# Whole fp32 products for the first two units, one load queue at the head, and three chunks bank by bank at the tail of a split-fp32 contraction

## The edit

Chunks 0 and 1, columns 0 to 511 (units 0 and 1), are multiplied as whole fp32 (`w_raw` with `z`), one product for each half of the output instead of three, and are not split. At the head the first weights are issued on SyncE's queue, behind the first quarters of x0 and x, instead of on ScalarE's queue. At the end the last three chunks are multiplied bank by bank instead of the last one, nine matmuls to a bank, and the last bank is cut into two parts of 256 columns, of which one is done as the sixth part and the other as the last. The counts that the engines wait for are shifted by the two units that are no longer rounded.

```diff
 PAIR = 2
 PAIRS = CHUNKS // PAIR
+WHOLE = PAIR
 FIRST_PIECE_DONE = 4 * PIECE
 WARM_UP = 16
+LAST_CHUNKS = 3
 def steps_done(g, j):
     return len(UNITS) + (g - 1) * CHUNKS + j + 1
+def rounds_done(g, j):
+    return steps_done(g, j) - WHOLE
...
     wl_ready = nc.alloc_semaphore("wl_ready")
     chunk_multiplied = nc.alloc_semaphore("chunk_multiplied")
-    bank_done = nc.alloc_semaphore("bank_done")
-    act_bank_copied = nc.alloc_semaphore("act_bank_copied")
-    dve_bank_copied = nc.alloc_semaphore("dve_bank_copied")
+    part_done = nc.alloc_semaphore("part_done")
+    act_part_copied = nc.alloc_semaphore("act_part_copied")
+    dve_part_copied = nc.alloc_semaphore("dve_part_copied")
     out_stored = nc.alloc_semaphore("out_stored")
...
-        banks = [(h, n) for n in range(BLOCKS) for h in range(HALVES)]
-        act_banks = range(0, len(banks), 2)
-        dve_banks = range(1, len(banks), 2)
+        MIDDLE = BATCH - NB // 2
+        parts = [(0, 0, NB), (1, 0, NB), (0, NB, 2 * NB), (1, NB, 2 * NB), (0, 2 * NB, 3 * NB),
+                 (1, 3 * NB, MIDDLE), (1, 2 * NB, 3 * NB), (0, 3 * NB, BATCH), (1, MIDDLE, BATCH)]
+        act_parts = range(0, len(parts), 2)
+        dve_parts = range(1, len(parts), 2)
+        EARLY_PART = 5
         def load_unit(queue, to, quarters, halves, u):
...
                     load_unit(sync, x0_rot[:, 0, first:last], x0_quarters, x0_halves, u)
                 load_unit(sync, x_rot[:, j, first:last], x_quarters, x_halves, u)
+                if u == 0:
+                    load_first_w(sync, 0)
                 if u == 2:
                     load_first_w(sync, 1)
...
             sync.dma_start(bias[:], bias_cols[:, :]).then_inc(bias_loaded, DMA)
+            sync.wait_ge(chunk_multiplied, WHOLE)
             def load_group(g):
...
-            for copied, i in enumerate(dve_banks):
-                h, n = banks[i]
-                sync.wait_ge(dve_bank_copied, copied + 1)
-                sync.dma_start(out_t[h, :, cols(n)], out_sb[:, h, cols(n)]).then_inc(out_stored, DMA)
-            sync.wait_ge(out_stored, DMA * len(banks))
+            for copied, i in enumerate(dve_parts):
+                h, first, last = parts[i]
+                sync.wait_ge(dve_part_copied, copied + 1)
+                sync.dma_start(out_t[h, :, first:last], out_sb[:, h, first:last]).then_inc(out_stored, DMA)
+            sync.wait_ge(out_stored, DMA * len(parts))
         @block.scalar
...
                 nc.scalar.copy(zh[:, j % RING, first:last], z[:, j % RING, first:last]).then_inc(zh_ready, 1)
-            load_first_w(act, 0)
             round_pair(0)
-            for u in range(len(UNITS)):
+            for u in range(WHOLE, len(UNITS)):
                 round_unit(u)
                 if u == 2:
...
             act.wait_ge(bias_loaded, DMA)
-            for copied, i in enumerate(act_banks):
-                h, n = banks[i]
-                act.wait_ge(bank_done, i + 1)
-                nc.scalar.activation(out_sb[:, h, cols(n)], acc[:, h, cols(n)], ACT.Identity,
-                                     bias=bias[:, h:h + 1]).then_inc(act_bank_copied, 1)
-                act.wait_ge(act_bank_copied, copied + 1)
-                act.dma_start(out_t[h, :, cols(n)], out_sb[:, h, cols(n)]).then_inc(out_stored, DMA)
+            for copied, i in enumerate(act_parts):
+                h, first, last = parts[i]
+                act.wait_ge(part_done, i + 1)
+                nc.scalar.activation(out_sb[:, h, first:last], acc[:, h, first:last], ACT.Identity,
+                                     bias=bias[:, h:h + 1]).then_inc(act_part_copied, 1)
+                act.wait_ge(act_part_copied, copied + 1)
+                act.dma_start(out_t[h, :, first:last], out_sb[:, h, first:last]).then_inc(out_stored, DMA)
         @block.vector
...
-                dve.wait_ge(zl_ready, steps_done(g, j - RING))
+                dve.wait_ge(zl_ready, rounds_done(g, j - RING))
                 nc.vector.tensor_tensor(z[:, j % RING, :], x0_rot[:, slot, :], x_rot[:, j, :],
                                         ALU.mult).then_inc(z_ready, 1)
             def z_rest(g, j):
-                dve.wait_ge(zh_ready, steps_done(g, j))
+                dve.wait_ge(zh_ready, rounds_done(g, j))
                 dve.wait_ge(chunk_multiplied, steps_done(g, j - RING))
...
                 dve.wait_ge(unit_loaded[u], DMA * unit_loads[u])
                 if slot_free(u):
-                    dve.wait_ge(zl_ready, slot_free(u))
+                    if u < 2 * PIECE + WHOLE:
+                        dve.wait_ge(chunk_multiplied, u - 2 * PIECE + 1)
+                    dve.wait_ge(zl_ready, slot_free(u) - WHOLE)
                 nc.vector.tensor_tensor(z[:, j % RING, first:last], x0_rot[:, 0, first:last],
                                         x_rot[:, j, first:last], ALU.mult).then_inc(z_ready, 1)
                 j, first, last = UNITS[u]
-                dve.wait_ge(zh_ready, u + 1)
+                dve.wait_ge(zh_ready, u + 1 - WHOLE)
                 if slot_free(u):
                     dve.wait_ge(chunk_multiplied, slot_free(u))
...
-            pair_rest(0)
             unit_product(0)
             unit_product(1)
             unit_product(2)
-            unit_rest(0)
-            unit_rest(1)
+            pair_rest(0)
             unit_product(3)
             pair_rest(1)
             unit_product(4)
+            unit_rest(2)
             unit_product(5)
-            unit_rest(2)
+            unit_rest(3)
             unit_product(6)
-            unit_rest(3)
+            unit_rest(4)
             unit_product(7)
-            unit_rest(4)
             unit_product(8)
             unit_rest(5)
...
             dve.wait_ge(bias_loaded, DMA)
-            for i in dve_banks:
-                h, n = banks[i]
-                dve.wait_ge(bank_done, i + 1)
-                nc.vector.tensor_scalar(out_sb[:, h, cols(n)], acc[:, h, cols(n)], bias[:, h:h + 1], None,
-                                        ALU.add).then_inc(dve_bank_copied, 1)
+            for i in dve_parts:
+                h, first, last = parts[i]
+                dve.wait_ge(part_done, i + 1)
+                nc.vector.tensor_scalar(out_sb[:, h, first:last], acc[:, h, first:last], bias[:, h:h + 1], None,
+                                        ALU.add).then_inc(dve_part_copied, 1)
         @block.tensor
...
-                pe.wait_ge(zh_ready, count)
+                pe.wait_ge(zh_ready, count - WHOLE)
                 for n in blocks:
                     product(wl, zh, j, 0, n, start=start)
...
                     product(wh, zh, j, 1, n)
-                pe.wait_ge(zl_ready, count)
+                pe.wait_ge(zl_ready, count - WHOLE)
                 for h in (1, 0):
                     for n in blocks:
...
                 return done
+            def whole(u):
+                pe.wait_ge(z_ready, u + 1)
+                if u == 0:
+                    pe.wait_ge(first_w_loaded[0], DMA)
+                unit_pass(w_raw, z, u, start=(UNITS[u][0] == 0)).then_inc(chunk_multiplied, 1)
             def high_wh(u):
-                pe.wait_ge(zh_ready, u + 1)
-                if u in (0, 2, 2 * PIECE, 2 * PIECE + 2):
+                pe.wait_ge(zh_ready, u + 1 - WHOLE)
+                if u in (2, PIECE, 2 * PIECE, 2 * PIECE + 2):
                     pe.wait_ge(wh_ready, UNITS[u][0] // PAIR + 1)
                 unit_pass(wh, zh, u, start=(UNITS[u][0] == 0))
             def high_wl(u):
-                if u in (0, 2, 2 * PIECE, 2 * PIECE + 2):
+                if u in (2, PIECE, 2 * PIECE, 2 * PIECE + 2):
                     pe.wait_ge(wl_ready, UNITS[u][0] // PAIR + 1)
                 unit_pass(wl, zh, u)
             def low(u):
-                pe.wait_ge(zl_ready, u + 1)
+                pe.wait_ge(zl_ready, u + 1 - WHOLE)
                 unit_pass(wh, zl, u).then_inc(chunk_multiplied, 1)
-            high_wh(0)
-            high_wl(0)
-            high_wh(1)
-            high_wl(1)
-            low(0)
+            whole(0)
+            whole(1)
             high_wh(2)
-            low(1)
             high_wl(2)
             high_wh(3)
...
                 for j in range(CHUNKS):
                     chunk(g + 1, j)
-            for j in range(CHUNKS - 1):
+            for j in range(CHUNKS - LAST_CHUNKS):
                 chunk(GROUPS - 1, j)
-            pe.wait_ge(zl_ready, steps_done(GROUPS - 1, CHUNKS - 1))
-            for h, n in banks:
-                product(wh, zh, CHUNKS - 1, h, n)
-                product(wl, zh, CHUNKS - 1, h, n)
-                product(wh, zl, CHUNKS - 1, h, n, stop=True).then_inc(bank_done, 1)
+            def last_product(w, zz, j, part, stop=False):
+                h, first, last = part
+                wj = w[:, j // PIECE, j % PIECE, h * P:(h + 1) * P]
+                return nc.tensor.matmul(acc[:, h, first:last], wj, zz[:, j % RING, first:last], start=False,
```

(10 more changed lines are left out.)

## The computation

```python
B, FIELD, H_PREV, H_NEXT = (2048, 128, 128, 256)   # sizes of this case
def _L0_rec_ref(x0, x, W, b):
    outer = x0[:, :, None] * x[:, None, :]
    out = jnp.einsum('bfp,ofp->bo', outer, W) + b
    return out[:, :, None]
```

## Where the time went without the edit

| | |
|---|---|
| time, median of 3 runs | 711.26 us (710.45 to 711.83) |
| profiled execution, its own time | 710.42 us |
| its span | 708.4 us |
| TensorE matmuls (PE) busy | 702.8 us, 99% |
| TensorE weight loads (PEld) busy | 578.4 us, 82% |
| VectorE (DVE) busy | 612.2 us, 86% |
| ScalarE (ACT) busy | 282.1 us, 40% |
| granted TensorE clock, mean over the span | 0.998 of full speed |

### One profiled run, no edit

One profiled execution on the slowest core, in us unless ns is written; L12 is line 12 of the kernel. 1 busy time (PEld: TensorE's weight loads), 2 busy tenths in 40 slices (PEclk: granted clock), 3 DMA queues, 4 the chain that ended last, 5 costly groups with the idle time before them and its releaser, 6 DMA issues.

```text
span 708.4 us, 7757 instructions
## 1 busy us (share of the span) xinstructions
PE 702.8 (99%) x3088; PEld 578.4 (82%) x3088; DVE 612.2 (86%) x319; ACT 282.1 (40%) x179; POOL 0.2 (0%) x4
## 2 busy tenths in 40 slices
PE   9999999999999999999999999999999999999997
PEld 6888888888888888888888888888888888888886
DVE  7999999989888888888988889888888988888851
ACT  5444444334433343344334433443334334433421
POOL 0000000000000000000000000000000000000000
PEclk9999999999999999999999999999999999999999
DMA  9920202021020200202002010020101201000003
GB/s 344 367 90 30 90 13 77 30 76 43 30 89 0 89 30 30 89 0 89 30 30 89 25 64 30 30 89 30 59 30 36 83 30 62 27 30 0 1 1 118
DMA packets 11672, 44.16 MB, mean 62 GB/s; under 512 B 1424, under 2 KB 1424, under 8 KB 9744
## 3 DMA queue, kind: packets, MB, share of 16 engines
q1 hardware_dynamic: 10944, 42.74, 16.9%
q10 hardware_dynamic: 720, 1.31, 0.6%
HBM read 41.94 MB, written 2.10 MB: 62 GB/s over the span
## 4 chain that ended last, share of the span: by engine, by line
PE 99%; DVE 0%; issue 0%
PE acc L392 98%; PE acc L425 1%; DVE x_rot L384 0%; DVE zeros L269 0%
## 5 line engine op out<-in xcount | busy, mean ns | idle before, releaser
L204 ACT CAST zh<-z 128x2048 fp32r<-128x2048 f32 x120 | 229.9, 1916 | 381.7 <-PE acc L392 348.8
L283 DVE TENSOR_TENSOR zl<-z,zh 128x2048 fp32r<-128x2048 f32 x120 | 274.7, 2289 | 72.5 <-ACT zh L204 72.5
L392 PE MATMUL acc<-zh,wh 128*128 128x512 f32 x1024 | 275.6, 389 | 0.0
L392 PE MATMUL acc<-zh,wl 128*128 128x512 f32 x1024 | 275.3, 389 | 0.0
L275 DVE TENSOR_TENSOR z<-x_rot 128x2048 f32<-128x2048 f32 x120 | 274.1, 2284 | 0.0
L392 PE MATMUL acc<-zl,wh 128*128 128x512 f32 x1024 | 255.8, 389 | 0.0
L392 PEld LDWEIGHTS acc<-zh,wl 128*128 128x128 f32 x1024 | 192.3, 188 | 40.0
L392 PEld LDWEIGHTS acc<-zh,wh 128*128 128x128 f32 x1024 | 191.9, 188 | 40.4 <-ACT zh L232 0.6
L392 PEld LDWEIGHTS acc<-zl,wh 128*128 128x128 f32 x1024 | 192.1, 188 | 40.0 <-DVE zl L301 0.2
L307 DVE TENSOR_TENSOR wl<-w_raw,wh 128x1024 fp32r<-128x1024 f32 (+1 forms) x34 | 39.3, 1156 | 3.9 <-ACT wh L195 3.9
L195 ACT CAST wh<-w_raw 128x1024 fp32r<-128x1024 f32 (+1 forms) x34 | 33.8, 995 | 2.0 <-DMA w_raw<-w_first 2.0
(11 more groups left out here) (2 smaller groups left out, 0.2 us busy)
## 6 DMA issues: line engine op xcount, KB each, us to landing
x_rot<-x_rows SPq DMA_DIRECT2D x15, 1024.0 KB, 4.8
w_raw<-w_pieces SPq DMA_DIRECT2D x30, 512.0 KB, 3.3
x_rot<-x_halves SPq DMA_DIRECT2D x13, 512.0 KB, 11.7
x_rot<-x_quarters SPq DMA_DIRECT2D x10, 256.0 KB, 4.9
out_t<-x_rot ACTq DMA_DIRECT2D x4, 256.0 KB, 3.0
out_t<-x_rot SPq DMA_DIRECT2D x4, 256.0 KB, 3.1
w_raw<-w_first SPq DMA_DIRECT2D x3, 256.0 KB, 5.9
w_raw<-w_first ACTq DMA_DIRECT2D x1, 256.0 KB, 3.7
```

The source lines that it names most:

```text
L204: nc.scalar.copy(zh[:, j % RING, :], z[:, j % RING, :]).then_inc(zh_ready, 1)
L283: nc.vector.tensor_tensor(zl[:, j % RING, :], z[:, j % RING, :], zh[:, j % RING, :].bitcast(f32), ALU.subtract).then_inc(zl_ready, 1)
L392: return nc.tensor.matmul(acc[:, h, cols(n)], wj, zz[:, j % RING, cols(n)], start=start, stop=stop)
```

## Expected

TensorE was taken to bound the kernel from first to last product. The head losing about 0.2 us and the tail gaining about 0.9 gave -0.7 us from 711.26, so 710.5 us, between 709.3 and 712.0.

## Timing with the edit

The edit hardly moved the run time (-0.17%).

| | before | after |
|---|---|---|
| time, median of 11 runs each | 710.45 us (710.14 to 711.83) | 709.27 us (708.85 to 709.85) |
| ratio, 95% interval | | 0.9983 (0.9975 to 0.9991) |
| profiled execution, its own time | 710.42 us | 709.14 us |
| its span | 708.4 us | 707.3 us |

The change is 1.2 us faster (710.45 x 0.0017), with an interval of 0.6 to 1.8 us. That is small against the span, but clear of the noise. The 11 runs of the kernel before hold the three from which the 711.26 us came.

A forecast was written before the change was run, and what follows sets the result against it.

The forecast's parts named there:

- TensorE is full, so only start, work and tail count: Whole kernel: TensorE sets the time from first to last product; 3072 products take 696.69 us, weight-load waits only 1.0.
- the tail: After the last product: copy 0.75 to 0.45 us, store 3.1 to 2.3, narrow matmuls cost 0.2; gains about 0.9 us.
- the narrow matmuls: End of kernel: 18 matmuls of 256 columns may not hide behind their weight loads; 0.2 us allowed.
- the head loses what it gains: Start of kernel: earlier start and fewer waits against dearer whole fp32 matmuls; loses about 0.2 us.
- whole products: Head: four whole fp32 matmuls, taken as 3.6 us, replace twelve products of 2.7 us; 0.9 us more.
- vanished waits: Head: most other waits, about 0.5 us, should vanish, as VectorE forms two rests less and TensorE is longer busy.
- the bound on the start: Head: matmuls of zeros last until 7.35 us unchanged, so the first product comes forward by 0.2 us at most.
- the start of the sum: Time of the kernel before, median 711.26 us of three runs, from which the forecast subtracted 0.7 us.
- No measurable change: Verdict on the whole kernel's time: the sum of -0.7 us counts as same, chance 0.73.
- the strongest rival: Head: first products no longer wait for a rounding and a rest; alone about 1 us less; no chance given.

## Afterwards

### Why the prediction was right in its parts and wrong in its time

**The cause.** The whole gain lies in the end of the kernel. With the new end alone and the old head the kernel took 709.32 us, with the new head alone and the old end 710.57; the change as a whole 709.27, the kernel before 710.45. What follows the last product shrank from 4.36 us to 3.01, for two reasons, of which the second works only with the first. In the kernel before, a bank of 256 KB was finished every 0.68 us, which is 385 GB/s, while the eight stores, 2.10 MB, moved in about 6.4 us, which is 330 GB/s; the median store landed 3.1 us after its issue. With nine matmuls to a bank instead of three, one comes every 2.04 us, finds nothing ahead of it and lands in 2.5 us: that spacing alone, with eight whole banks, left 3.74 us behind the last product. (Its time, 710.16 us, is by itself not clear of the noise; the landing times are.) Cutting the last bank in two then takes the last copy from 0.75 to 0.47 us and the last store to 128 KB, which lands in 2.1: 3.01 us. The cut without the spacing gave nothing: 710.80 us, 4.44 us behind the last product, its 128 KB store landing after 3.4.

**Right: TensorE is full, so only start, work and tail count.** The prediction took TensorE as busy from its first product to its last, and looked only at the two ends and at the added work. In the changed kernel the last product indeed moved by only 0.25 us, with the new head alone by 0.46.

**Right in sign and mechanism, mis-sized: the tail.** It was to gain 1.1 us by a smaller copy (0.3) and a store that is smaller and not queued (0.8). The copy gave 0.28; the store lands in 2.1 us instead of 3.1, which is 1.0. This term was mis-sized: 2.3 us was taken for a store of half the size, a little under the shortest one shown (2.5), while a 128 KB store that no queue holds up took 2.0 to 2.1. The whole tail, from the last product on, gave 1.35 us, and less 0.1 for the narrow matmuls about 1.25, where 0.9 was forecast.

**Right in sign, its terms partly by luck: the head loses what it gains.** It was to lose 0.2 us: 0.9 more for whole products, less 0.2 for the start and 0.5 for vanished waits. Four whole products took 3.44 us against 2.72, so 0.72 more and not 0.9. The waits do not reliably vanish. Those of the weight loads for ScalarE and VectorE sum to 0.8 us in the kernel before and to nothing in the other trace with the old head; in the four traces with the new head they sum to 0.2, 0.2, 1.1 and 2.3. By the last low pass of the first group these four stand at 44.62 (the changed kernel), 44.96, 44.88 and 45.22 us, against 44.50 and 44.56 with the old head, so the head loses 0.1 to 0.7 us inside the span. Against that, 0.2 us are gained outside the recorded span in every run with the new head, for a reason that no run shows and that was in no term. So alone the head measured no difference in time: 710.57 us, ratio 1.0000 (0.9991 to 1.0009). The Trainium skill, FP8 and Floating Point Precision, TensorE Precision Notes, gives true fp32 four passes; 0.86 us a product, or 0.215 for each of four, agrees with that, although the trace shows two matmuls of 0.43 us and not four.

**Wrong: the bound on the start.** The start was to come forward by 0.2 us at most, because the zeros of the warm-up last until 7.35 us in the trace of before. That moment isn't fixed. In the changed kernel the products begin at 7.07 us in the chain instead of 7.35, with the new head alone at 7.43. The first product's weights were loaded at 7.07 and 7.34 us in two traces with the old head, and at 6.56, 6.60, 6.70 and 7.05 in four with the new one. An earlier start is worth little: with the old head the start at 7.34 was only 0.06 us behind the one at 7.07 by the end of the first group (44.56 against 44.50), since an earlier start meets waits for ScalarE and VectorE (0.4 us at 19.6) that the later one doesn't.

**Nearly right: the narrow matmuls.** 0.2 us were allowed for 18 matmuls of 256 columns. They follow each other every 0.119 us, where half of a wide one would be 0.113, so 0.1 us.

**Wrong: the time itself, first by the start of the sum, then by the size of the tail.** The forecast was 0.7 us less, from a median of 711.26, so 710.5 with a range of 709.3 to 712.0; the time was 709.27, just under it. As a change, 1.2 us less lies well inside that range, which runs from 2.0 less to 0.7 more than its own start. The 1.3 us between forecast and time have two parts. The step that failed most was the start of the sum, which was 0.8 us too high: 711.26 is the middle of three runs, and 11 runs put the same kernel at 710.45, 33 others at 710.43. The table of the kernel before had a hint of that: the profiled execution's own time was 710.42. From there the same 0.7 us would have led to 709.7. The other 0.5 us are in the difference, which was 1.2 us and not 0.7, though its interval, 0.6 to 1.8 us, holds 0.7 too; by the traces most of it is the tail, 1.25 us where 0.9 was summed, and the rest the head, which cost nothing on balance and not 0.2. "No measurable change" did not hold either: 1.2 us is only 0.17%, but its interval leaves out zero.

**Against the strongest rival, that the head makes the gain,** speaks the kernel with the new head and the old end: 710.57 us, no faster than before. What stays open is whether the head would gain with another order of its loads. With every load on one queue ScalarE could begin to round the first weights only at 5.4 to 6.5 us, where with the two queues of the old head it was 4.2 to 4.4, and in all four traces VectorE waited for the second unit's x, until 6.1 to 7.5 us. A kernel with the whole products and the old queues wasn't tried.

### What to carry to other kernels

When the busiest engine is full from start to end, look at what follows its last instruction: there a microsecond of copy and store is a microsecond of the total. Space the last stores so far apart that the data of one have moved before those of the next begin (here 2.04 us apart; each still landed 2.5 us after its issue, so the next was already issued), by finishing output tile after tile over more of the reduction, and only then make the last one small; a small store behind a queue of large ones is as slow as they are. And work out a forecast from a difference, but set it on a start that many runs support, and compare that start with the profiled execution's own time: with a sum of under a microsecond, the median of three runs was the largest error.

### What the runs showed of the hardware

- A store of 256 KB issued about 2 us or more after the one before it lands 2.4 to 2.5 us after its issue. One of 128 KB lands in 2.0 to 2.1, in the changed kernel and with the new tail alone, although the last one is issued only 0.8 us after a store of 256 KB on the other queue. When stores follow each other every 0.7 us, 128 KB takes 3.4 to 3.5 us, no less than the stores of 256 KB around it (3.0 to 3.3). The Trainium skill, DMA: Bandwidth & Descriptors, Anatomy of one DMA — SWDGE (gpsimd) path, has for DMAs issued from GpSimd a fixed cost of about 2 us that size doesn't change and a part that grows with the bytes; by its figures 128 and 256 KB would take 2.3 and 2.6 us, an estimate. These stores were issued by SyncE and ScalarE, a path that the section doesn't measure; they come 0.1 to 0.3 us below these figures, with 0.4 to 0.5 us for 128 KB more.
- A whole fp32 product of 128 x 128 by 512 columns is two matmul records, 0.43 us apart, and costs 0.86 us; three fp32r products of the same shape cost 0.68. So it takes work from ScalarE and VectorE and adds 0.18 us a product to TensorE.
- The zeros of the warm-up are 0.43 us apart at first and 0.21 later, and in six traces the change comes at six times, from 4.5 to 7.1 us, while the first matmul always begins at 1.2 and the granted clock reads 1.00 from 1.2 to 7.5 us in each of them. The weight loads of the zeros and of the first products in the kernel with only one chunk bank by bank, as the timeline shows them (L446 are the zeros, L413 the products):

```profile
4.53 1.39 PEld L446 LDWEIGHTS acc<-zeros 128*128 128x128 bf16 x7 [0.23 <-issue]
6.60 0.30 PEld L413 LDWEIGHTS acc<-z,w_raw 128*128 128x128 f32 x2 [0.67 <-issue]
```

The last seven loads of the zeros follow each other at the fast pace from 4.53 us on, and the next load comes after 0.67 us of idling; the chain of waits names the transfer of the first weights, which lasted until 6.49 us. The last loads of the zeros in the kernel with the new tail alone:

```profile
6.29 0.15 PEld L432 LDWEIGHTS acc<-zeros 128*128 128x128 bf16 x1 [0.28 <-issue]
6.71 0.15 PEld L432 LDWEIGHTS acc<-zeros 128*128 128x128 bf16 x1 [0.28 <-issue]
7.12 0.10 PEld L432 LDWEIGHTS acc<-zeros 128*128 128x128 bf16 x1 [0.26 <-issue]
```

Here the slow pace lasts to 7.12 us. A start read from one trace is uncertain by some tenths of a microsecond.
